# Retimed waits, 64-row products, masks on TensorE, a folded last feed-forward and idle transposes in an eight-core transformer layer

## The chip, the cores and the metric

One Trainium2 chip, eight cores, each running the same program on its own share, without talking to each other. The time is the device time of the slowest core, in microseconds.

## The reference

Input x is 2 x 2048 x 256 in this kernel's shapes (batch 2, `S` = 2048 tokens, `D` = 256). Four residual steps, each on a layer norm without scale:

```python
x = x + attn_a(ln(x))   # 16 heads of 64, linear: q (k^T v) / 8, then W_o
x = x + ffn(ln(x))      # ln(x) W^T + pooled(ln(x)) @ disha, pooled sums 4 groups of 64
x = x + attn_b(ln(x))   # 16 heads of 16, rotary, causal softmax, biases on q, k, v, o
x = x + ffn(ln(x))      # the same weights
```

Everything is f32. The linear attention is algebra on one matrix: with the Gram matrix G of ln(x), each head gives a product of W_k, G and W_v, and all heads together one 256 x 256 matrix M, so that attn_a(ln(x)) = ln(x) M. The feed-forward is one 256 x 256 matrix too (`weff`, the weights plus the tiled disha).

## The kernel before, in words

A core holds one batch of x (16 tiles of 128 tokens, 4 groups of 4 tiles) and computes keys and values for all of it, but queries and output for its own quarter only, 512 tokens (`OWN`), interleaved so that each core has the same causal work. All engines are programmed by hand; each engine's block is one list of instructions in order, tied by semaphores (`wait_ge`, `then_inc`). Nothing is planned at run time.

First part. For each group: statistics (VectorE, L637 to L650), root and normalisation (ScalarE), Gram matrix and transposes (TensorE, L1028 and L866). Then the small chain: t1 = G W_v (L1044), kv per head (L1061), u = kv W_o (L1069), M (L1078), each copied out of PSUM by ScalarE and VectorE. `kvT` holds two heads per 128 x 128 block with zeros beside them, so a product of u has 128 rows. Then a stream over the groups: x plus attention (L884 with `m_sb`), transposes, feed-forward (L884 with `weff`), the third norm (`third_norm` on ScalarE, `scale_and_shift` on VectorE, L650), transposes, keys, queries and values (L932, L938, L884 with `wqkvo`).

Keys and queries are rotated by VectorE (`swapped`, `sines`, `rotated`) and GpSimd (`cosines`; for groups 2 and 3 also `sines` and `rotated`), and split in three bf16 parts `hml`: `high` and `middle` (ScalarE), `rest` between them, `low` (GpSimd). SP spreads the parts by DMA into `kst` and `qst`, 96 rows a head (six products of parts). Rows 96 and 97 hold the negated row maxima as two bf16 numbers, so that the scores leave TensorE with their maximum subtracted.

Second part. A query's maximum comes from "maxima tiles": four heads of 32 rows by up to 512 keys (L959), reduced by VectorE (L719, or with the mask added, L716). 160 such tiles and a few other items (`rows`, `back`, `ctx`, `wo`, `turn`, `ffn`) pass through a ring of PSUM banks in the order `MAX_ORDER`: TensorE fills (`bank_of_maxima`), VectorE empties. The first 20 tiles and `rows` of block 0 stand before the loop (EARLY, FIRST, SECOND), all others beside its steps (`BESIDE`, written by `maxima_plan` from due steps per block).

The loop has 96 steps in 8 blocks (two halves of 256 queries, four units of four heads): 8 key tiles per block in half 0, 16 in half 1. A step: scores (L1002), exponential (ScalarE, L606), for key tiles on the diagonal a masking by GpSimd (`hide_future`, L429), weighted values (L1018, `weigh`), two steps behind. TensorE works in pairs of steps. At a block's end the sum is copied out, transposed and divided ("back"). Block maxima are negated, split in bf16 parts (L756, L758, L760), transposed (L965), copied (L721) and sent to `qst` by SP (L318).

The end: the last block's values are transposed, become `ctxT` (L613), and go twice through `wo` (L1147, feature-major, added to `x3T`; then token-major, added to `xo`, L855); the feed-forward of `x3T` (L884 with `weff`) is scaled and added (L843) after the statistics of `xo`, and stored.

## Time and profile before

| | us |
|---|---|
| median of 3 runs | 274.81 (274.15 to 275.77) |
| the profiled execution, its own time | 273.4 |
| its span (slowest core, core 0) | 271.6 |
| spans of the eight cores | 268.6 to 271.6 |
| PE, DVE, ACT, POOL busy | 236.4, 178.8, 133.0, 75.9 |
| mean granted TensorE clock | 0.962 |

PE is TensorE, PEld its weight loads, DVE VectorE, ACT ScalarE, POOL GpSimd, SP the queue that issues DMAs. Busy time is summed over the span; it says little by itself, since the stages have different limits. An L number is a line of the kernel; a helper's line (L884, L866) serves several stages, told apart by the tensors named. Tensors that share a region carry the region's name: `region_p` is the rotation's work space and the probabilities, `region_k` the first part's weights and later `kst`, `region_t` the transposed activations, `region_r` the rotary table and later `xo` and `vals`. A product of f32 shows as two records.

### The profile page before, as it was taken

How to read it: one execution, taken by the hardware profiler on the slowest of the kernel's cores; microseconds unless marked ns; L12 is line 12 of the kernel's file. 1: busy time of each engine (PE TensorE's matmuls, PEld its weight loads, DVE VectorE, ACT ScalarE, POOL GpSimd, SP SyncE). 2: the span in 40 equal slices, each digit the busy share in tenths (PEclk: the TensorE clock that was granted, in tenths of full speed). 3: DMA queues.
4: the chain of work that ended last, by engine and by line, in shares of the span. 5: the costliest groups of instructions: out<-in, count | busy, mean ns of one | idle time of the engine just before them, and what ended most of it. 6: DMA issues, size and time to landing. Idle time of an engine off the chain costs nothing.

```text
span 271.6 us, 6355 instructions; the slowest of 8 cores (268.6 to 271.6 us)
## 1 busy us (share of the span) xinstructions
PE 236.4 (87%) x2417; PEld 158.1 (58%) x2417; DVE 178.8 (66%) x466; ACT 133.0 (49%) x218; POOL 75.9 (28%) x100
## 2 busy tenths in 40 slices
PE   0999999999999897798496989899999999889964
PEld 0896587888677564544153545465565555556543
DVE  3531330688647979858989799779899899043124
ACT  3683120033663554844326344466575676744640
POOL 4001000000041526749938323261222221210200
PEclk9999999999999999999777799799999999999989
DMA  5999920000001928503904661000000000000011
GB/s 160 271 306 353 329 95 1 19 0 2 1 0 32 207 52 197 93 0 84 208 3 110 148 114 27 4 2 2 3 3 2 3 4 2 1 2 1 2 39 39
DMA packets 21071, 19.86 MB, mean 73 GB/s; under 512 B 7986, under 2 KB 20018, under 8 KB 20914
## 3 DMA queue, kind: packets, MB, share of 16 engines
q1 hardware_dynamic: 21042, 19.46, 28.0%
q8 instruction: 20, 0.33, 0.5%
q14 instruction: 9, 0.07, 0.1%
HBM read 10.37 MB, written 0.52 MB: 40 GB/s over the span
## 4 chain that ended last, share of the span: by engine, by line
PE 58%; DVE 19%; ACT 8%; issue 5%; POOL 4%; DMA 3%; SPq 1%; POOLq 0%; DVEq 0%; ACTq 0%
PE ps L884 11%; PE ps L1002 10%; PE ps L959 9%; PE ps L1018 7%; DVE pm L719 7%; PE ps L1028 5%; PE ps L866 4%; PE ps L1044 3%; PE ps L1078 3%; DVE ps L716 2%; DMA qst<-hml 2%; ACT region_p L606 2%; PE ps L938 2%; DVE region_p L692 2%; ACT hml L504 1%
## 5 line engine op out<-in xcount | busy, mean ns | idle before, releaser
L606 ACT ACTIVATE region_p<-ps 128x1024 f32<-128x1024 f32 (+3 forms) x96 | 69.2, 773 | 53.9 <-PE ps L1002 53.6
L719 DVE TENSOR_REDUCE pm<-ps 128x1 f32<-128x512 f32 x96 | 62.6, 686 | 10.7 <-PE ps L959 9.5
L959 PE MATMUL ps<-region_k,qst 96*32 96x512 bf16 (+3 forms) x640 | 49.1, 368 | 12.7 <-DMA qst<-hml 5.8
L429 POOL TENSOR_TENSOR region_p<-region_p,seen 128x128 int32<-128x128 int32 x64 | 28.6, 456 | 87.1 <-ACT region_p L606 87.1
L1002 PE MATMUL ps<-qst,region_k 98*128 98x256 bf16 (+7 forms) x384 | 40.1, 248 | 1.9 <-ACT region_p L606 1.7
L1018 PE MATMUL ps<-region_p,vu 128*17 128x256 f32 (+7 forms) x768 | 40.7, 332 | 0.5 <-ACT region_p L606 0.4
L1002 PEld LDWEIGHTS ps<-qst,region_k 98*128 98x128 bf16 x384 | 30.3, 100 | 13.4 <-ACT region_p L606 6.1
L959 PEld LDWEIGHTS ps<-region_k,qst 96*32 96x32 bf16 x640 | 14.6, 96 | 31.9 <-DVE pm L716 16.5
L716 DVE CUSTOM_DVE_ANT_0 ps<-ps,masks 128x128 f32<-128x128 f32 (+1 forms) x64 | 31.0, 495 | 3.2 <-PE ps L959 2.9
L1018 PEld LDWEIGHTS ps<-region_p,vu 128*17 128x17 f32 x768 | 20.7, 100 | 16.8 <-issue 3.2
L381 POOL TENSOR_TENSOR region_p<-region_p,region_r 128x1024 f32<-128x1024 f32 x4 | 9.4, 2358 | 68.0 <-ACT region_p L488 68.0
L884 PE MATMUL ps<-wqkvo,region_t 128*128 128x256 f32 x80 | 20.4, 397 | 0.1
L1028 PE MATMUL ps<-region_k 128*128 128x256 f32 (+1 forms) x64 | 13.8, 379 | 7.1 <-ACT region_k L520 7.1
L884 PEld LDWEIGHTS ps<-wqkvo,region_t 128*128 128x128 f32 x80 | 15.0, 197 | 3.3 <-issue 1.0
L1028 PEld LDWEIGHTS ps<-region_k 128*128 128x128 f32 x64 | 12.0, 226 | 8.4 <-issue 7.0
L456 ACT ACTIVATE region_p<-ps 128x512 f32<-128x512 f32 x16 | 8.6, 587 | 15.0 <-PE ps L866 14.9
L884 PE MATMUL ps<-m_sb,region_p 128*128 128x256 f32 x64 | 14.4, 380 | 0.6 <-DVE m_sb L786 0.6
L932 PE MATMUL ps<-region_t,wqkvo 128*128 128x512 f32 x32 | 14.8, 599 | 0.0
L884 PE MATMUL ps<-weff,region_p 128*128 128x256 f32 x64 | 14.5, 380 | 0.0
L884 PEld LDWEIGHTS ps<-m_sb,region_p 128*128 128x128 f32 x64 | 12.0, 190 | 2.5 <-ACT m_sb L545 1.0
L884 PEld LDWEIGHTS ps<-weff,region_p 128*128 128x128 f32 x64 | 11.9, 190 | 1.9 <-issue 0.4
L410 POOL TENSOR_TENSOR hml<-region_p,hml 128x1280 bf16<-128x1280 f32 x4 | 10.5, 2614 | 7.4 <-ACT hml L511 7.2
(112 smaller groups left out, 285.1 us busy)
## 6 DMA issues: line engine op xcount, KB each, us to landing
region_k<-hml SPq DMA_DIRECT2D x24, 256.0 KB, 3.5
region_r<-in_rope SPq DMA_DIRECT2D x1, 2048.0 KB, 15.4
x<-in_x SPq DMA_DIRECT2D x3, 512.0 KB, 9.3
qst<-hml SPq DMA_DIRECT2D x24, 64.0 KB, 3.1
region_k<-in_wvT_a SPq DMA_DIRECT2D x1, 1024.0 KB, 14.6
region_k<-in_wkT_a SPq DMA_DIRECT2D x1, 1024.0 KB, 15.4
region_k<-in_woT_a SPq DMA_DIRECT2D x1, 1024.0 KB, 15.8
region_k<-in_wq_a SPq DMA_DIRECT2D x1, 1024.0 KB, 17.8
```

The source lines that it names most:

```text
L410: pool.tensor_tensor(hml[:, 2, :, :], kc[g % 2], hml[:, 1, :, :], ALU.subtract).then_inc(low_ok, 1)
L429: pool.tensor_tensor(tile, tile, seen[:, :].unsqueeze(1).to_broadcast([P, HG, OT]), ALU.mult).then_inc(hid_ok, 1)
L606: act.activation(prob[:, s % SLOTS_P, :, off:], ps[:, bank:bank + 2, :].rearrange("p b (h t) -> p (b h) t", t=QB)[:, :, off:], ACT.Exp, sc ...
L716: dve.tensor_tensor_reduce(bank[:, 0:keys], bank[:, 0:keys], mask_q[:, GTOK - keys:], 1.0, 3 * NEG, ALU.add, ALU.max, to).then_inc(mx_done, 1)
L719: dve.tensor_reduce(to, bank, AX.X, ALU.max).then_inc(mx_done, 1)
L866: last = pe.transpose(ps[:, bank, (2 * c + t) * P:(2 * c + t + 1) * P], tile_of(2 * half + t)[:, c * P:(c + 1) * P], ident[:, :])
L884: last = pe.matmul(ps[:, bank, (j % 2) * D:(j % 2 + 1) * D], lhsT[:, c, j * P:(j + 1) * P], w[:, c, :], start=(c == chunks[0]), stop=(c == ...
L932: last = pe.matmul(ps[:, bank, :], wk[:, c, n * P:(n + 1) * P], xt[:, c, :], start=(c == 0), stop=(c == KC - 1))
L959: last = pe.matmul(ps[h * COLS:(h + 1) * COLS, bank, 0:keys], qst[0:KROWS, u * HG + h, (j * GT + a) * OT:(j * GT + a + 1) * OT], kst[0:KRO ...
L1002: last = pe.matmul(to[:, off:], kst[:, u * HG + h, kb * P:(kb + 1) * P], qst[:, u * HG + h, half * QB + off:(half + 1) * QB], start=True, ...
L1018: last = pe.matmul(ps[h * COLS:h * COLS + VW, OV, off:QB], vu[:, kb, u * HG + h, :], prob[:, s % SLOTS_P, h, off:], start=(kb == 0), stop= ...
L1028: last = pe.matmul(ps[:, KB + c, c * P:D], tile[:, c * P:(c + 1) * P], tile[:, c * P:D], start=(g == 0 and j == 0), stop=(g == GROUPS - 1 ...
```

## The change

It touches many places; they fall into these parts.

- `first_pair`: tiles 0 and 1 of group 0 get their own deviation, reciprocal, shift and normalisation.
- t1 goes to banks 2, 3, 6, 7 and no longer waits for the last transposes' copies; `kvT` has no zeros, and u takes 16 products of 64 x 64; `wq_a` comes in four transfers; M is computed in two halves, and the stream's first matmul waits for the first alone.
- `scale_and_shift(3, g)` for g of 2 and 3 is four `tensor_scalar` of one column.
- On VectorE `rest(1)` is gone (now GpSimd's) and `seen` stands earlier; on ScalarE `keys(2)` stands before `middle(1)`, `middle(2)` before the loop, `high(3)` a step later; on GpSimd `sines(3)` and `rotated(3)` stand at steps 2, 4 and 6; `keys_queries_values(3, n)` stands before its maxima tiles. The rows of block 0 are sent from ScalarE's queue.
- Diagonal maxima tiles of j < 2 are masked by four added matmuls (identity by `hide_q`).
- Block maxima: one reduce, a transpose of f32, a copy to bf16 and one scalar_tensor_tensor that makes the two parts.
- The plan orders unit 0's and 1's tiles of j = 2 and 3 differently: 50 instead of 44 maxima tiles stand up to step 17.
- The last unit's second chunk of W_o times `weff` is made at steps 88 and 89 (`wo_ffn`), the known part of the last feed-forward after step 90, and the end needs no `x3T` sum.
- `idle_turns`: four transposes of the identity into bank 1, at three places of the end.

```diff
-        t for u in range(UNITS) for j in (2, 3) for t in tiles_of(u, j)]
+        t for t in tiles_of(0, 2) + tiles_of(1, 2)[:8] + tiles_of(0, 3) + tiles_of(1, 2)[8:] + tiles_of(1, 3)] + [
+        t for u in (2, 3) for j in (2, 3) for t in tiles_of(u, j)]
...
+    at[FOLD_STEP].append(("wo turned", 1))
+    at[FOLD_STEP + 1].append(("wo ffn", 1))
...
+            if s == 2:
+                sines(3)
+            if s in (4, 6):
+                rotated(3, slice(s // 2 - 2, s // 2 - 1))
+            if s == 8:
...
+        act.wait_ge(pair_var, 1)
+        act.activation(sd[:, e, 0:2], mv[:, e, 0:2, 1], ACT.Sqrt, bias=eps[:, 0:1]).then_inc(pair_sd, 1)
+        act.wait_ge(pair_nb, 1)
+        for j in range(2):
+            act.activation(xn1[:, 0, j, :], x[:, j, :], ACT.Identity,
+                           bias=nb[:, e, j:j + 1], scale=rs[:, e, j:j + 1]).then_inc(xn_ok, 1)
...
+        keys(2)
         middle(1)
-        keys_queries(2)
+        queries(2)
...
+        keys(3)
+        queries(3)
         high(2)
-        values(3)
+        act.wait_ge(mx_done, MAX_INDEX["rows", 0] + 1)
+        for h in range(HG):
+            act.dma_start(qst[KROWS:SROWS, h, 0:QB], m_row[:, 0, h * OT:(h + 1) * OT]).then_inc(m_first, 16)
+        values(3, (0,))
+        middle(2)
+        values(3, (1,))
...
+            if ln == 3 and g >= 2:
+                for j in range(GT):
+                    last = dve.tensor_scalar(nb[:, e, j:j + 1], mv[:, e, j, 0:1], rs[:, e, j:j + 1], -1.0, ALU.mult, ALU.mult)
+                last.then_inc(nb_ok, 1)
...
-                if c == j:
-                    keys = (a + 1) * P
+                keys = (a + 1) * P if c == j else GTOK
+                if c == j and j >= 2:
                     dve.tensor_tensor_reduce(bank[:, 0:keys], bank[:, 0:keys], mask_q[:, GTOK - keys:], 1.0, 3 * NEG,
                                              ALU.add, ALU.max, to).then_inc(mx_done, 1)
                 else:
-                    dve.tensor_reduce(to, bank, AX.X, ALU.max).then_inc(mx_done, 1)
+                    dve.tensor_reduce(to, bank[:, 0:keys], AX.X, ALU.max).then_inc(mx_done, 1)
...
-                dve.tensor_copy(m_row[:, item[1], :], bank[0:2 * JA, 0:P // 2].bitcast(BF16)).then_inc(mx_done, 1)
+                n = item[1]
+                dve.tensor_copy(m_high[:, :], bank[0:2 * JA, 0:P]).then_inc(high_ok, 1)
+                dve.wait_ge(high_ok, n + 1)
+                dve.scalar_tensor_tensor(m_row[:, n, :], m_high[:, :], take[:, 0:1], bank[0:2 * JA, 0:P],
+                                         ALU.mult, ALU.add).then_inc(mx_done, 1)
...
-            dve.tensor_reduce(nm[:, n, :], pm[:, n, :, :], AX.X, ALU.max, negate=True).then_inc(nm_ok, 1)
-            dve.wait_ge(nm_ok, 3 * n + 1)
-            dve.tensor_copy(nmb[:, n, 0, :], nm[:, n, :]).then_inc(nm_ok, 1)
-            dve.wait_ge(nm_ok, 3 * n + 2)
-            dve.tensor_tensor(nmb[:, n, 1, :], nm[:, n, :], nmb[:, n, 0, :], ALU.subtract).then_inc(nm_ok, 1)
+            dve.tensor_reduce(nm[:, n, :, :], pm[:, n, :, :].unsqueeze(1).to_broadcast([P, 2, JA, GROUPS]), AX.X, ALU.max,
+                              negate=True).then_inc(nm_ok, 1)
...
-        dve.wait_ge(wo_ok, 1)
         for t in range(2):
-            to = x3T[:, :, QB + t * P:QB + (t + 1) * P]
-            dve.tensor_tensor(to, ps[:, TB, :].rearrange("p (c t) -> p c t", c=KC)[:, :, t * P:(t + 1) * P], to,
-                              ALU.add).then_inc(x3_ok, 1)
-        dve.wait_ge(wo_ok, 2)
-        dve.tensor_tensor(xo[:, 2:4, :], ps[:, TB + 1, :].rearrange("p (t d) -> p t d", t=2), xo[:, 2:4, :], ALU.add).then_inc(x3_ok, 1)
-        dve.wait_ge(x3_ok, 3)
+            dve.wait_ge(wo_ok, t + 1)
+            dve.tensor_tensor(xo[:, 2 + t, :], ps[:, TB + t, t * D:(t + 1) * D], xo[:, 2 + t, :], ALU.add).then_inc(x3_ok, 1)
+        dve.wait_ge(x3_ok, 2)
         statistics(CLOSE, lambda j: xo[:, j, :], range(2, 4), CLOSE * GT + 2)
-        finish(1, lambda t: ps[:, MB + t, t * D:(t + 1) * D])
+        finish(1, lambda t: ps[:, YB, t * D:(t + 1) * D])
...
+            if g == 0:
+                pe.wait_ge(m_act, 1)
+                pe.matmul(ps[:, TB, 0:D], xnT1[:, 0, 0:P], m_sb[:, 0, :], start=True, stop=False)
+                pe.wait_ge(m_dve, 1)
+                pe.matmul(ps[:, TB, 0:D], xnT1[:, 1, 0:P], m_sb[:, 1, :], start=False, stop=True)
...
+                if c == j and j < 2:
+                    for h in range(HG):
+                        last = pe.matmul(ps[h * COLS:(h + 1) * COLS, bank, a * P:keys], ident_b[:, 0:OT], hide_q[:, :],
+                                         start=False, stop=True)
...
+                last = pe.transpose(ps[0:2 * JA, bank, 0:P], nm[:, n, :, :].rearrange("p o n -> p (o n)"), ident[:, :])
...
+                elif what == "wo turned":
+                    for c in range(KC):
+                        last = pe.transpose(ps[:, bank, c * P:(c + 1) * P], wo[:, KC - 1, c * P:(c + 1) * P], ident[:, :])
+                elif what == "wo ffn":
+                    for c in range(KC):
+                        last = pe.matmul(ps[:, bank, 0:D], wo_turned[:, c * P:(c + 1) * P], weff[:, c, :],
+                                         start=(c == 0), stop=(c == KC - 1))
...
-            for r in range(4 * n, 4 * n + 4):
-                last = pe.matmul(ps[:, r // 2, (r % 2) * D:(r % 2 + 1) * D], kvT[:, r, :], woT_a[:, r, :], start=True, stop=True)
-                if r % 2 == 1:
-                    last.then_inc(u_ok, 1)
-        pe.wait_ge(wq_in, 16)
+            for i in (2 * n, 2 * n + 1):
+                for part, heads in enumerate(((0, 2), (3, 1))):
+                    for to, head in enumerate(heads):
+                        rows, r = slice(head % 2 * DKA, (head % 2 + 1) * DKA), 2 * i + head // 2
+                        last = pe.matmul(ps[to * DKA:(to + 1) * DKA, 2 * part + n, (i % 2) * D:(i % 2 + 1) * D],
+                                         kvT[rows, r, :], woT_a[rows, r, :], start=True, stop=True)
+                    if i % 2 == 1:
+                        last.then_inc(u_ok, 1)
...
+        for c in range(KC):
+            for i, r in enumerate((0, 1, 4, 5, 2, 3, 6, 7)):
+                if c == 0 and i % 2 == 0:
+                    pe.wait_ge((u_act, u_dve)[i // 2 % 2], i // 4 + 1)
                 last = pe.matmul(ps[:, KB + c, 0:D], wq_a[:, r, c * P:(c + 1) * P], u_sb[:, r, :],
-                                 start=(r == 0), stop=(r == PAIRS - 1))
-        last.then_inc(m_ok, 1)
-        pe.wait_ge(m_act, 1)
-        pe.wait_ge(m_dve, 1)
+                                 start=(i == 0), stop=(i == PAIRS - 1))
+            last.then_inc(m_ok, 1)
...
+            if s == PARTIAL_STEP:
+                pe.wait_ge(mx_done, MAX_INDEX["wo turned", 1] + 1)
+                for t in range(2):
+                    for c in range(KC):
+                        pe.matmul(ps[:, YB, t * D:(t + 1) * D], x3T[:, c, QB + t * P:QB + (t + 1) * P], weff[:, c, :],
+                                  start=(t == 0 and c == 0), stop=False)
...
+        def idle_turns():
+            for _ in range(IDLE_TURNS):
+                pe.transpose(ps[:, 1, 0:P], ident[:, :], ident[:, :])
         for s in range(len(STEPS) - PV_LAG, len(STEPS)):
             weigh(s)
+        idle_turns()
         bank_of_maxima(("back", len(BLOCKS) - 1))
+        idle_turns()
 
 
         pe.wait_ge(mx_done, len(MAX_ORDER))
         transposes(0, 1, lambda j: vals[:, j, :], range(KC - 1, KC)).then_inc(c_tr, 1)
+        idle_turns()
         pe.wait_ge(c_sb, 1)
-        for c in range(KC):
-            last = pe.matmul(ps[:, TB, c * QB:(c + 1) * QB], wo[:, KC - 1, c * P:(c + 1) * P], ctxT[:, KC - 1, QB:],
-                             start=True, stop=True)
-        last.then_inc(wo_ok, 1)
-        for j in range(2, 4):
-            last = token_major(j, TB + 1, ctxT, wo, range(KC - 1, KC))
-        last.then_inc(wo_ok, 1)
-        for j in range(2, 4):
-            pe.wait_ge(x3_ok, j - 1)
-            token_major(j, MB + j % 2, x3T, weff).then_inc(ff_ok, 1)
+        for t in range(2):
+            token_major(2 + t, TB + t, ctxT, wo, range(KC - 1, KC)).then_inc(wo_ok, 1)
+        for t in range(2):
+            last = pe.matmul(ps[:, YB, t * D:(t + 1) * D], ctxT[:, KC - 1, QB + t * P:QB + (t + 1) * P], wo_ffn,
+                             start=False, stop=(t == 1))
+        last.then_inc(ff_ok, 1)
```

## Rows read from the trace of the kernel before

**Rows 1.** Busy time by stretch: engine busy (x instructions), granted clock, DMA share, GB/s.

```profile
46.20:70.00 23.80, 23.72 (x120) 20.67 (x120) 17.87 (x60) 5.45 (x13) 0.00 (x0) 1.00 0.03 6
125.00:161.00 36.00, 27.43 (x399) 15.05 (x398) 31.73 (x85) 15.78 (x24) 23.56 (x25) 0.81 0.53 114
180.40:219.20 38.80, 38.09 (x622) 21.93 (x620) 35.13 (x86) 25.62 (x35) 9.56 (x17) 1.00 0.01 2
```

**Rows 2.** Order of time: start, us, engine, line, operation, and idle before; block maxima.

```profile
132.24 0.54 DVE L758 CAST nmb<-nm 128x8 bf16<-128x8 f32 x1
132.72 2.87 POOL L400 TENSOR_TENSOR region_p<-region_p 128x1280 f32<-128x1280 f32 x1
132.81 2.80 DVE L760 TENSOR_TENSOR nmb<-nm,nmb 128x8 bf16<-128x8 f32 x1
...
143.86 2.50 DVE L760 TENSOR_TENSOR nmb<-nm,nmb 128x8 bf16<-128x8 f32 x1
...
158.78 0.17 DVE L760 TENSOR_TENSOR nmb<-nm,nmb 128x8 bf16<-128x8 f32 x1
```

**Rows 3.** Order of time, the third norm's shift on VectorE and GpSimd beside it.

```profile
65.51 0.16 DVE L650 SCALAR_TENSOR_TENSOR nb<-mv,rs 128x4 f32<-128x4 f32 x1
...
91.28 2.35 POOL L381 TENSOR_TENSOR region_p<-region_p,region_r 128x1024 f32<-128x1024 f32 x1 [8.54 <-ACT region_p L488]
...
91.65 1.99 DVE L650 SCALAR_TENSOR_TENSOR nb<-mv,rs 128x4 f32<-128x4 f32 x1
...
106.95 2.10 DVE L650 SCALAR_TENSOR_TENSOR nb<-mv,rs 128x4 f32<-128x4 f32 x1
```

**Rows 4.** Order of time, the first group.

```profile
4.38 0.75 DVE L643 BATCH_NORM_STATS2 st<-x 128x6 f32<-128x256 f32 x2
...
7.07 5.46 PE L1028 MATMUL ps<-region_k 128*128 128x256 f32 x16 [7.07 <-ACT region_k L520]
...
13.62 2.78 PE L1028 MATMUL ps<-region_k 128*128 128x256 f32 x16
```

**Rows 5.** Order of time, TensorE in the small chain.

```profile
25.09 7.11 PE L1044 MATMUL ps<-region_k 128*128 128x512 f32 x16 [0.66 <-ACT region_p L456]
...
32.99 2.08 PE L1061 MATMUL ps<-region_k 128*64 128x64 f32 x64
...
35.00 3.72 PE L1069 MATMUL ps<-region_k 128*128 128x256 f32 x16
...
46.24 7.15 PE L884 MATMUL ps<-m_sb,region_p 128*128 128x256 f32 x32 [0.61 <-DVE m_sb L786]
```

**Rows 6.** Order of time, two of the steps that are moved.

```profile
104.66 1.16 PE L938 MATMUL ps<-region_t,wqkvo 128*128 128x128 f32 x8 [1.25 <-ACT region_p L484]
...
122.17 2.67 SPq L318 DMA_DIRECT2D qst<-m_row  x4
```

**Rows 7.** VectorE's groups by line and form: busy us, mean ns, idle before.

```profile
L719 DVE TENSOR_REDUCE pm<-ps 128x1 f32<-128x512 f32 x96 | 62.6, 686 | 10.7 <-PE ps L959 9.5
...
L716 DVE CUSTOM_DVE_ANT_0 ps<-ps,masks 128x512 f32<-128x512 f32 x16 | 11.1, 696 | 1.4 <-PE ps L959 1.4
...
L716 DVE DVE_READ_ACCUMULATOR2_ANT pm<- 128x1 f32 x64 | 8.9, 140 | 0.0
...
L705 DVE TENSOR_TENSOR region_p<-region_p,hml 128x1280 f32<-128x1280 f32 x2 | 3.0, 1493 | 2.7 <-ACT hml L504 2.7
```

**Rows 8.** Order of time, TensorE in two of the last pairs of steps.

```profile
255.44 0.73 PE L1002 MATMUL ps<-qst,region_k 98*128 98x256 bf16 x8
...
257.17 0.70 PE L1002 MATMUL ps<-qst,region_k 98*128 98x256 bf16 x8 [0.28 <-ACT region_p L606]
257.80 0.74 PE L1018 MATMUL ps<-region_p,vu 128*17 128x256 f32 x16
```

**Rows 9.** Order of time in the tail.

```profile
262.61 2.07 PE L1147 MATMUL ps<-region_t,wqkvo 128*128 128x256 f32 x4 [0.56 <-ACT region_t L613]
...
266.18 0.69 DVE L855 TENSOR_TENSOR region_r<-ps,region_r 128x512 f32<-128x512 f32 x1 [0.71 <-PE ps L884]
```

**Rows 10.** Busy time and granted clock of one microsecond of the tail.

```profile
263.00:264.00 1.00, 1.00 (x3) 0.78 (x3) 0.00 (x0) 0.00 (x0) 0.00 (x0) 0.50 0.50 168
```

174 lines of the change are left out of this document (103 added, 71 removed).

## The prediction

> **What bounds the kernel now.** I read the busy time by stretch first, with the granted clock in the same row [rows 1]: from 46 to 70 us TensorE is busy 23.72 of 23.80 us, from 180 to 219 us TensorE 38.09 and VectorE 35.13 of 38.8 us, but from 125 to 161 us TensorE only 27.43 of 36 us, at a mean clock of 0.81, while VectorE shows 31.73. That third stretch is where time lies. The order of time shows why [rows 2]: VectorE's L760, 128x8 elements, takes 0.17 us undisturbed, but 2.80 and 2.50 us where GpSimd works on region_p (its L400 runs from 132.72 for 2.87 us). VectorE was not busy there, it was held, and TensorE's bank ring waited for it. The same happens to L650 [rows 3]: 0.16 us alone, 1.99 and 2.10 us beside GpSimd's L381 of 2.35 us. So the bound is a chain TensorE-ScalarE-VectorE up to 125 us, VectorE (with GpSimd holding it) to 161 us, TensorE and VectorE together to 230 us, and after that TensorE, ScalarE and the serial end.
>
> The sum is made against the profiled execution: span 271.6 us, time 273.4 us, so 1.8 us lie outside the span. The median of the runs shown, 274.8 us, is 1.4 us above that execution; I add these 1.4 us at the end.
>
> **The change, part by part.**
>
> *Start (first_pair).* Tiles 0 and 1 get statistics, root, reciprocal and shift of their own, instead of waiting for the second half of group 0, whose statistics start at 4.38 us [rows 4]. That removes two BATCH_NORM_STATS (0.75 us) and their two small aggregates from in front of the first normalisation: the first Gram matmul goes from 7.07 to about 6.1 us. Group 0 runs at half the later rate (5.46 us for 16 records against 2.78 us); if the moment of the faster rate does not move with the start, only half is gained. Later groups follow, because their input is there when TensorE comes. Bounds 0.4 to 1.1, taken 0.9 us.
>
> *Small product chain.* t1 goes to free banks, so the 0.66 us wait for ScalarE [rows 5] goes; TensorE then waits for the flip alone: 0.6 us. u: 8 products of 128 rows become 16 of 64 rows by 64 columns in four corners of the array, 32 records instead of 16. Now 16 records of 256 columns take 3.72 us, 0.23 us each. If four corners run together 32 records cost 8 x 0.23 = 1.9 us; if only the two column halves do, 16 x 0.23 = 3.7 us, no change; if none, 7.4 us. L1061's 64 records of 64 columns take 2.08 us, 0.033 each, against a quarter of 0.23 = 0.058: column halves do run together. Row halves are not in the trace. I take 1.6 us gained, the nearest being that independent tiles overlap at all; bounds 1.8 gained to 3.7 lost, the last excluded by L1061, so 0. The Trainium skill, "TensorEngine Tiling (Array Packing)", section Available Configurations, has a 64x64 mode of four independent tiles; the trace agrees with that for columns, no row here shows it for rows. By that rule the four corners overlap, the 1.9 us case. The m product computes its first half first, so its copy and one matmul of the next stage replace the 0.61 us wait before L884: 0.4 us. The four wq_a transfers carry the same bytes and are due some 5 us after they land now; nothing. Together 0.9 + 0.6 + 1.6 + 0.4 = 3.5 us. From 46 to 70 us TensorE is full, so it keeps this and adds nothing; `seen` moves into a gap of VectorE.
>
> *Third norm of groups 2 and 3.* One scalar_tensor_tensor with two SBUF inputs becomes four tensor_scalar of one column. Undisturbed about 0.1 to 0.15 us each, 0.5 us; the held 1.99 and 2.10 us go, if the new form isn't held. Then xn3 of group 2 is ready 1.4 us earlier, and turn_third(2) with it. Next, keys(2) ahead of middle(1) on ScalarE removes TensorE's 1.25 us wait before L938 [rows 6], and rest(1), 1.5 us a time as VectorE's L705 [rows 7], goes to GpSimd (up to 2.9 us there by L400 of rows 2, mostly behind ScalarE's keys(2)), which lets after_ffn(3) start earlier. At turn_third(3) that sums to about 3.0 us. Part is given back: K(3) now stands ahead of FIRST's tiles, so TensorE waits some 0.5 us for turned_third(3), and the four rows of block 0 are issued from ScalarE, 2.67 us of its queue by SP's row [rows 6], ahead of values(3) and middle(2), which are due before the first exponentials. I take 2.0 us; bounds 0.3 (VectorE held as before) to 3.2.
>
> Here a rule speaks against the change. The row shows a 128x8 CAST with one input that took 0.54 us [rows 2], against 0.17 us for L760's equally small instruction undisturbed, while GpSimd worked. The Trainium skill, "SBUF — State Buffer", section Who interferes with whom, says that copy, cast and tensor_scalar can enter a two-port mode and are then blocked by a GpSimd instruction. The cast agrees. By the rule tensor_scalar would be held as well, and these 2.0 us would be near 0.3 us.
>
> *Block maxima (rows).* CAST and L760 leave VectorE's SBUF side: now one reduce, a transpose of f32, a copy out of PSUM and a scalar_tensor_tensor with one input in PSUM. No row shows that last form beside GpSimd; those reading PSUM (L719, L716) show 0.69 us throughout, so I take no hold. It removes 2.80 - 0.17, 2.50 - 0.17 and 0.37 us, 5.3 us in all, in a stretch where VectorE ends last; and one VectorE instruction less per block, 7 x 0.2 = 1.2 us less. What is late next there is VectorE's own tiles, 0.6 us each. Bounds 3.5 to 8.
>
> *Mask by TensorE.* On the 32 diagonal tiles with j < 2, 18 of them in the loop, custom plus accumulator read becomes a plain reduce. 512 columns: 696 against 686 ns, and 140 ns of accumulator read that partly overlaps [rows 7]. So 0 to 2 us, taken 0.5 us. Four more matmuls of 128 columns, about 0.1 us, lie beside VectorE there.
>
> *Plan and GpSimd order.* Tiles move from half 1 to steps 0 to 23 (50 instead of 44 tiles up to step 17). With VectorE bounding both, neutral. GpSimd's sines(3) and rotated(3) move to steps 2, 4 and 6, about 3 and twice 1.5 us by L381 and L400 [rows 2, 3], each in front of a hide_future; a pair of steps has 4 to 6 tiles there, 2.5 to 3.7 us, so they nearly fit. SP issues group 3 later by as much; its first tile is needed only at step 17. Loop together: 5.3 + 1.2 + 0.5 = 7.0 us.
>
> *End.* The fold adds TensorE work before the last steps: 2 transposes 0.3, 4 records 0.9, 8 records 1.9, so 3.0 us. The last pairs start 1.73 us apart with 0.70 + 0.74 us of matmuls [rows 8]: 0.3 us free in each, 4 pairs hide 1.2, and 1.8 us show. In the tail the first addition needed L1147 and L884 and began at 266.18 [rows 9]. It now needs 4 records after 262.61 us: at the rate seen there (2.07 / 4) 2.1 us and a last addition of 0.42 us, done at 265.1 instead of 266.9 us, 1.8 us gained; at full rate (0.23) 2.9 us. The granted clock is 0.50 from 263 to 264 us [rows 10], the 1.2 GHz level. The idle turns raise TensorE's activity before it; 4 transposes cost about 0.5 us and end inside the copies they stand beside (0.6 us gaps), so nothing if the clock is full. Half-way, 2.3 us gained, net 0.5 us; bounds 1.1 gained to 0.9 lost.
>
> Sum: 3.5 + 2.0 + 7.0 + 0.5 = 13.0 us. 273.4 - 13.0 + 1.4 = **261.8 us**.
>
> **Rivals.**
> 1. *The shift is still held* (tensor_scalar waits for GpSimd), or u's rows do not overlap. The cast speaks for the first, the single column against it. Costs 1.7 or 1.6 us: 263.4, both 265.1 us.
> 2. *GpSimd becomes the wait of the loop's start.* cosines(3), low(2), then sines(3) stand ahead of the hides; if weigh waits for them, 3 to 4 us of the 5.3 us return: 265.5 us. For it: GpSimd is busy 23.56 of 36 us [rows 1]. Against: the same work stood ahead of the first hide before.
> 3. *More than the parts.* With no stalls the clock keeps full rate from 125 to 161 us (0.81 now) and both rings run smoother: 3 to 4 us more, 258 us.
> 4. *Slower: TensorE at its low rate in the loop's first part.* Place: 125 to 161 us, with more tiles and mask matmuls. Its 27.43 us at 0.81 are about 22 us at full rate, 44 us at half. If the clock stayed low throughout, the stretch would take 44 instead of about 29 us: 15 us lost, 276.8 us. It decides from some 14 us of loss, that is almost the whole stretch; the rows show it low only after gaps that go away.
> 5. *The parts do not meet the path*: the loop's gain is eaten by TensorE, as in 180 to 219 us. Then 3.5 + 2.0 + 2.0: about 267 us.
>
> **Chances.** Forecast 0.48 (own range 259.5 to 263.5), rival 1 0.18, rival 2 0.10, rival 3 0.12, rival 5 0.09, rival 4 and the like 0.03. 8 in 10 lie from 256.8 to 267.0 us. A measurement of this kernel can tell about 0.5% from no change; faster by more 0.96, within 0.01, slower 0.03.
>
> **What would show it.** First Gram matmul near 6.1 us; u's matmuls near 2 us; the start of the attention with m_sb 3.5 us earlier; the shift's tensor_scalar short beside GpSimd; the first L606 5 to 6 us earlier, at 122 to 123 us; no VectorE instruction of few elements above 0.5 us after it; the last maxima tile some 12 us earlier; clock 1.00 in the tail. Wrong if the loop's gain is under 3.5 us, or if 64-row matmuls show 0.12 us a record.

## The result and the profile after

The changed kernel takes 263.56 us (median of 6 runs, 262.53 to 265.28), against 274.8 us for the kernel before, run beside it: a ratio of 0.960, 95% interval 0.956 to 0.964, so 11.0 us or 4.0% less. The prediction was 261.8 us with a range from 256.8 to 267.0. The profiled execution has its own time 263.7 us and a span of 261.9 us on core 3, 9.7 us less than the 271.6 us before. Some executions run slower on a whole die, whatever the kernel, and ratios are taken between executions without that.

TensorE's order of time in the first part of the changed kernel (start, us, engine, line, operation, count, and in brackets the idle time before it), core 3:

```profile
33.41 1.96 PE L1149 MATMUL ps<-region_k 64*64 64x256 f32 x32
...
42.31 0.59 PE L971 MATMUL ps<-m_sb,region_p 128*128 128x256 f32 x2
...
106.06 1.04 PE L929 MATMUL ps<-ident,xn 128*128 128x128 f32 x8
108.49 1.96 PE L1000 MATMUL ps<-region_t,wqkvo 128*128 128x512 f32 x4 [1.39 <-ACT vu L527]
```

The 32 records of u take 1.96 us where 16 took 3.72 [rows 5]. The attention with m_sb starts at 42.31 us, 3.9 us ahead of 46.24 [rows 5]. This gain of the first part was forecast at 3.5. From then on one has to look at VectorE and GpSimd, same kernel and core:

```profile
87.94 2.38 POOL L406 TENSOR_TENSOR region_p<-region_p,region_r 128x1024 f32<-128x1024 f32 x1 [8.54 <-ACT region_p L519]
88.32 0.58 DVE L708 TENSOR_SCALAR nb<-mv,rs 128x1 f32<-128x1 f32 x4
...
102.68 0.57 DVE L708 TENSOR_SCALAR nb<-mv,rs 128x1 f32<-128x1 f32 x4
...
118.75 3.15 ACTq L622 DMA_DIRECT2D qst<-m_row  x4
...
125.26 1.51 ACT L650 ACTIVATE region_p<-ps 128x1024 f32<-128x1024 f32 x2 [0.98 <-PE ps L1080]
...
129.11 0.21 DVE L827 TENSOR_REDUCE nm<-pm 128x16 f32<-128x64 f32 x1
132.69 0.28 DVE L784 CAST m_high<-ps 16x128 bf16<-16x128 f32 x1 [0.89 <-PE ps L1037]
133.00 0.34 DVE L787 SCALAR_TENSOR_TENSOR m_row<-m_high,take,ps 16x128 bf16<-16x128 bf16 x1
```

The four one-column instructions take 0.58 us together although GpSimd's L406 starts before them and ends after them; the old single one took 1.99 us there [rows 3]. No instruction of the block maxima is held any more (0.21, 0.28, 0.34 us for the 2.80 and 2.50 of [rows 2]). But the first exponential stands at 125.26 us, 3.46 us earlier than before (128.72), a little less than the start's 3.93 us. On the mean of the eight cores it stands 2.3 us earlier, since four of them have a stretch at a low clock ahead of it, shown next.

**One program, two speeds.** What follows needs a look at all eight cores, because the metric is the slowest of them and they run the same program on data of the same size. The spans and clocks of four of them:

```profile
core 0: 261.5 us, clock 0.993
core 3: 261.9 us, clock 0.987
core 4: 258.5 us, clock 0.996
core 7: 259.3 us, clock 1.000
```

Core 7 first (its windows by two microseconds: width, busy time and instructions of PE, PEld, DVE, ACT, POOL, then the granted clock, DMA share, GB/s), then core 0 in the same stretch; below each, two rows of TensorE's order of time:

```profile
102.00:104.00 2.00, 0.67 (x16) 0.24 (x16) 1.68 (x9) 1.15 (x4) 2.00 (x1) 1.00 0.85 241
104.00:106.00 2.00, 2.00 (x18) 1.70 (x11) 2.00 (x3) 1.98 (x4) 2.00 (x2) 1.00 0.98 259
...
103.33 0.35 PE L1027 MATMUL ps<-region_k,qst 96*32 96x384 bf16 x4 [1.61 <-DVE pm L781]
104.05 1.99 PE L947 MATMUL ps<-wqkvo,region_t 128*128 128x256 f32 x8
```

```profile
102.00:104.00 2.00, 0.41 (x12) 0.20 (x16) 1.42 (x9) 1.15 (x5) 2.00 (x1) 1.00 0.93 257
104.00:106.00 2.00, 2.00 (x13) 1.41 (x14) 2.00 (x3) 1.98 (x4) 2.00 (x2) 0.65 1.13 239
106.00:108.00 2.00, 2.00 (x7) 1.54 (x6) 0.48 (x1) 0.95 (x2) 2.00 (x3) 0.50 0.99 186
...
103.59 0.35 PE L1027 MATMUL ps<-region_k,qst 96*32 96x384 bf16 x4 [1.60 <-DVE pm L781]
104.30 3.54 PE L947 MATMUL ps<-wqkvo,region_t 128*128 128x256 f32 x8
```

Both cores wait for VectorE in the same place for 1.6 us. Behind it core 7 keeps the clock, and core 0 goes down to 0.50, the 1.2 GHz level: eight records of L947 take 3.54 us there and 1.99 us on core 7. So a gap of TensorE has two prices, its own length and, on some cores, a stretch at the low level behind it. What makes one core fall and the other not stays open. I therefore read each run in three distances per core: the start S of the products with m_sb, from S to the first exponential of block 4 (the first of half 1), and from there to the end of the span. Worked out from the order of time of all eight cores of each profiled run:

| | S, mean | S to block 4, mean (lowest to highest) | block 4 to end, mean |
|---|---|---|---|
| before | 45.8 | 133.3 (132.8 to 134.2) | 91.3 |
| changed | 42.2 | 128.9 (127.8 to 130.3) | 89.4 |
| difference | 3.6 | 4.4 | 1.9 |

In the changed kernel S to block 4 is 127.8 us on the three cores without a low stretch (4, 6 and 7; I call such cores undisturbed) and 129.4 to 130.3 us on the other five (cores 0, 1, 2 and 5 are low once, at 104 to 108 us, core 3 twice, between 129 and 161 us). From the first exponential to block 4 the seven cores that are not low there take 44.83 to 44.85 us, core 3 takes 47.33. Before, all eight cores were low in that distance, at a mean clock of 0.83 to 0.87, and took 50.3 to 51.7 us. With distances at an equal clock the small edits can be told apart, where the ratios, with their ±0.4%, can't.

### The profile page after: what moved, and what is told of

It reads as the page before. It is cut to its first block, busy times and chain, and to the rows that moved or that the text cites. A ratio compares the mean times of both kernels' runs of the same rounds, so it can differ in the third digit from the quotient of the medians.

```text
span 261.9 us, 6655 instructions; the slowest of 8 cores (258.5 to 261.9 us)
## 1 busy us (share of the span) xinstructions
PE 235.5 (90%) x2579; PEld 156.9 (60%) x2579; DVE 168.8 (64%) x434; ACT 133.0 (51%) x219; POOL 79.2 (30%) x104
## 4 chain that ended last, share of the span: by engine, by line
PE 61%; DVE 22%; ACT 8%; issue 4%; DMA 3%; POOL 1%; SPq 0%; POOLq 0%; DVEq 0%; ACTq 0%
PE ps L1080 11%; PE ps L947 11%; PE ps L1027 10%; PE ps L1096 9%; DVE pm L781 9%; PE ps L1106 3%; PE ps L929 3%; DMA x<-in_x 3%; PE ps L1159 3%; PE ps L1120 3%; DVE region_p L746 2%; PE ps L1000 1%; ACT xn L502 1%; DVE region_p L758 1%; ACT region_p L650 1%
## 5 line engine op out<-in xcount | busy, mean ns | idle before, releaser
L781 DVE TENSOR_REDUCE pm<-ps 128x1 f32<-128x512 f32 (+2 forms) x128 | 76.3, 633 | 15.4 <-PE ps L1027 12.9
L1027 PE MATMUL ps<-region_k,qst 96*32 96x512 bf16 (+3 forms) x640 | 50.0, 360 | 8.1 <-DVE pm L781 6.3
L1096 PE MATMUL ps<-region_p,vu 128*17 128x256 f32 (+7 forms) x768 | 39.7, 326 | 0.5 <-ACT region_p L650 0.4
L1080 PE MATMUL ps<-qst,region_k 98*128 98x256 bf16 (+7 forms) x384 | 38.9, 244 | 1.2 <-ACT region_p L650 1.0
L406 POOL TENSOR_TENSOR region_p<-region_p,region_r 128x1024 f32<-128x1024 f32 x4 | 9.5, 2364 | 42.4 <-ACT region_p L519 42.4
L947 PE MATMUL ps<-wqkvo,region_t 128*128 128x256 f32 x80 | 19.8, 389 | 0.2
L778 DVE CUSTOM_DVE_ANT_0 ps<-ps,masks 128x128 f32<-128x128 f32 (+3 forms) x32 | 15.7, 490 | 1.5 <-PE ps L1027 1.2
L1106 PEld LDWEIGHTS ps<-region_k 128*128 128x128 f32 x64 | 11.5, 218 | 8.6 <-issue 6.1
L947 PEld LDWEIGHTS ps<-wqkvo,region_t 128*128 128x128 f32 x80 | 14.3, 190 | 3.5 <-issue 1.2
L1000 PE MATMUL ps<-region_t,wqkvo 128*128 128x512 f32 x32 | 14.7, 598 | 1.4 <-ACT vu L527 1.4
L947 PE MATMUL ps<-weff,region_p 128*128 128x256 f32 x64 | 14.5, 380 | 0.0
L947 PE MATMUL ps<-m_sb,region_p 128*128 128x256 f32 x60 | 13.4, 379 | 0.0
L947 PEld LDWEIGHTS ps<-weff,region_p 128*128 128x128 f32 x64 | 11.9, 190 | 1.9 <-issue 0.4
L947 PEld LDWEIGHTS ps<-m_sb,region_p 128*128 128x128 f32 x60 | 11.3, 190 | 1.5
L435 POOL TENSOR_TENSOR hml<-region_p,hml 128x1280 bf16<-128x1280 f32 x4 | 11.5, 2864 | 2.5 <-ACT hml L542 2.5
```

Source lines behind the costliest of these rows:

```text
L406: pool.tensor_tensor(kc[g % 2][:, :, 0:GTOK], kf[:, :, 0:GTOK], rope[:, 0:1, cols].to_broadcast([P, KC, GTOK]), ALU.mult).then_inc(cos_ok, 1)
L435: pool.tensor_tensor(hml[:, 2, :, :], kc[g % 2], hml[:, 1, :, :], ALU.subtract).then_inc(low_ok, 1)
L778: dve.tensor_tensor_reduce(bank[:, 0:keys], bank[:, 0:keys], mask_q[:, GTOK - keys:], 1.0, 3 * NEG, ALU.add, ALU.max, to).then_inc(mx_done, 1)
L781: dve.tensor_reduce(to, bank[:, 0:keys], AX.X, ALU.max).then_inc(mx_done, 1)
L947: last = pe.matmul(ps[:, bank, (j % 2) * D:(j % 2 + 1) * D], lhsT[:, c, j * P:(j + 1) * P], w[:, c, :], start=(c == chunks[0]), stop=(c == ...
L1000: last = pe.matmul(ps[:, bank, :], wk[:, c, n * P:(n + 1) * P], xt[:, c, :], start=(c == 0), stop=(c == KC - 1))
```

## The experiments

Times are compared by ratio to the kernel before, run on the same chip beside each (274.0 to 276.8 us); the changed kernel is 0.960. The first four runs share the chip with the 276.8 us, where the low stretches are more and longer in every kernel, so there above all the cores' distances count. A ratio's difference of 0.01 is 2.7 us. Where two ratios are compared, each has ±0.4% or so.

**The order of K(3) and the first maxima tiles.** The tiles stand ahead of the keys again:

```diff
-            keys_queries_values(3, (n,))
             for item in FIRST[0:4] if n == 0 else FIRST[2 + 2 * n:4 + 2 * n]:
                 bank_of_maxima(item)
+            keys_queries_values(3, (n,))
```

> The changed kernel with one order undone: before the loop each pair of FIRST's maxima tiles stands ahead of keys or queries of group 3 again. Theory A (the order of K(3) gave back the gain): after turn_third(3), now at 106.1 us, TensorE waits 1.39 us before K(3) and VectorE stands 4.4 us without a tile; with tiles first that wait is filled, the first exponential comes 1 to 2 us earlier than 125.3 us, and the time is 261.6 to 262.6 us. Theory B (the last wait before the loop is the rows of block 0, issued from ScalarE over 3.15 us): the first exponential stays within 0.4 us of 125.3 and the time within 0.5 us of 263.6.

Measured: 264.81 us, 0.958 [0.952, 0.964]; neither theory came. The slowest core's first exponential came at 128.67 us, 3.4 us later than core 3's of the changed kernel, but its S was 0.5 us later, and it was low from 109.5 to 116.5 us, where core 3 of the changed kernel was not (four records of L1000 take 3.78 us for 1.96). Core 0, not low before block 4, takes 83.3 us from S to the first exponential and 128.2 us to block 4, the two best cores 82.9 and 127.7; in the changed kernel these are 82.9 to 83.0 and 127.8. So the old order would not have brought the third norm's gain back. From the first exponential to block 4 seven of the eight cores take 44.85 us, as above: the loop's first half takes up nothing of a later first exponential.

What held it shows in the first tile behind turn_third(3), in the kernel before (core 0), in this run (core 5) and in the changed kernel (core 4):

```profile
113.10 0.47 PE L959 MATMUL ps<-region_k,qst 96*32 96x512 bf16 x8
...
110.12 0.47 PE L1027 MATMUL ps<-region_k,qst 96*32 96x512 bf16 x8 [1.78 <-DMA qst<-hml]
...
109.45 0.46 PE L1027 MATMUL ps<-region_k,qst 96*32 96x512 bf16 x8
```

Behind S these are 66.9, 66.9 and 68.1 us. In this run the tile waits 1.7 to 2.2 us on every core, by the profile for the DMA of `qst` from `hml`, and stands where it stood before: turn_third(3) came 2.0 us earlier, the split queries did not. The changed kernel spends that time on K(3).

**The third norm's shift** as one scalar_tensor_tensor again:

```diff
-            if ln == 3 and g >= 2:
+            if ln == 9 and g >= 2:
```

> The changed kernel with the third norm's shift of groups 2 and 3 as one scalar_tensor_tensor again. Theory A (the single-column form escapes GpSimd and this reaches the loop): both shifts are held about 2 us again in place of 0.58, the first exponential comes 1.0 to 2.5 us later than 125.3, time 264.6 to 266. Theory B (what it gains is given back before the loop, because K(3) waits for something else): the shifts are held, turn_third(2) and turn_third(3) are later by 1 to 2 us, but the first exponential by under 0.5 us, time 263.4 to 264.1.

Measured: 265.4 us, 0.961 [0.956, 0.967]. L711 is held again, 1.98 and 1.76 us on core 0. By the ratio it costs nothing that can be told, but by cores it does: four cores ran at clock 1.00 throughout and all took 129.2 us from S to block 4, where the undisturbed cores of the changed kernel took 127.8. It is there at the first exponential already (84.4 us from S for 82.9 to 83.0), as theory A had it. The edit is worth 1.4 us on such a core. The slowest core hides it, since in the changed kernel that one had lost 2.5 us by its clock.

**The block maxima** as before, the rest changed:

```diff
-            dve.tensor_reduce(nm[:, n, :, :], pm[:, n, :, :].unsqueeze(1).to_broadcast([P, 2, JA, GROUPS]), AX.X, ALU.max,
-                              negate=True).then_inc(nm_ok, 1)
+            dve.tensor_reduce(nm[:, n, :], pm[:, n, :, :], AX.X, ALU.max, negate=True).then_inc(nm_ok, 1)
+            dve.wait_ge(nm_ok, 3 * n + 1)
+            dve.tensor_copy(nmb[:, n, 0, :], nm[:, n, :]).then_inc(nm_ok, 1)
+            dve.wait_ge(nm_ok, 3 * n + 2)
+            dve.tensor_tensor(nmb[:, n, 1, :], nm[:, n, :], nmb[:, n, 0, :], ALU.subtract).then_inc(nm_ok, 1)
...
```

> The changed kernel with the block maxima made as before (reduce, cast, tensor_tensor in SBUF, transpose of bf16, one copy). Theory A (this edit carries the loop's gain, whatever GpSimd does when): cast and tensor_tensor are held by sines(3), rotated(3) or rest(3) for 2 to 5 us in all, time 266.5 to 269.5. Theory B (GpSimd's new order already keeps its long instructions away from the block maxima): no holds above 0.5 us, one VectorE instruction more per block, time 263.8 to 265.

Measured: 276.53 us, 1.000 [0.996, 1.003]: the whole gain is gone, 10.8 us, theory A's mechanism at more than twice its size. VectorE's order of time in that kernel, slowest core:

```profile
117.58 2.60 DVE L825 CAST nmb<-nm 128x8 bf16<-128x8 f32 x1
120.22 2.26 DVE L827 TENSOR_TENSOR nmb<-nm,nmb 128x8 bf16<-128x8 f32 x1
...
146.06 2.42 DVE L825 CAST nmb<-nm 128x8 bf16<-128x8 f32 x1
```

and its windows there and behind, columns as above:

```profile
120.00:125.00 5.00, 2.38 (x13) 1.44 (x17) 4.14 (x5) 0.00 (x0) 3.13 (x3) 0.62 0.51 135
...
135.00:140.00 5.00, 4.84 (x61) 2.51 (x58) 4.08 (x10) 1.30 (x2) 3.90 (x5) 0.50 0.02 4
...
150.00:155.00 5.00, 4.73 (x61) 2.33 (x53) 3.74 (x8) 1.68 (x3) 3.31 (x3) 0.50 0.29 80
```

Held time adds up to 2.60 + 2.26 + 2.42 us less some 0.5, 6.8 us. S to block 4 grew by 11.5 us (to 140.4 on the mean). I put the rest of that down to the clock, 0.93 on the mean over that distance for 0.99; the two were not measured apart. S and block 4 to end are as in the changed kernel (42.5, 89.0 us). That the new kernel needs this edit more than the old one did (next run) has a reason in the trace: by its other edits block 0's maxima now fall beside GpSimd's `rest(2)` (from 117.55 us, 2.60 us) and `cosines(3)` (from 120.11, 2.34), where in the kernel before the two instructions took 0.17 us each.

**The block maxima alone**, put into the kernel before:

> The kernel before with one part of the change alone: block maxima by one reduce, a transpose in f32, a copy to bf16 and one scalar_tensor_tensor that makes both parts. Forecast's term for it: 5.3 us of held VectorE instructions and 1.2 us of one instruction less a block, 6.5 us in all, bounds 3.5 to 8. Theory A (the term is this edit's own): 268 to 271.5 us for 274.8, ratio 0.976 to 0.988, block 4 starting 3 to 5 us earlier than in the kernel before (180.4 us), no VectorE instruction of few elements above 0.5 us after the first score. Rival B (undoing it in the changed kernel lost the whole 10.8 us because the new order of GpSimd and of ScalarE, and the masks on TensorE, depend on it; alone it gives less): ratio 0.988 to 0.996. Rival C (it carries nearly the whole gain by itself): ratio 0.960 to 0.972.

Measured: 271.84 us, 0.989 [0.985, 0.993], 3.0 us, rival B; block 4 at 179.61 for 180.44 us. On the mean of the cores S to block 4 is 0.9 us shorter and block 4 to end 1.4 us. No block-maxima instruction is held, but TensorE's order of time shows what is late in its place:

```profile
134.06 0.24 PE L967 MATMUL ps<-region_k,qst 96*32 96x128 bf16 x4 [0.27 <-DVE pm L722]
136.97 1.48 PE L1025 MATMUL ps<-region_p,vu 128*17 128x256 f32 x16 [2.67 <-POOL region_p L435]
```

and GpSimd's, same kernel:

```profile
130.96 2.62 POOL L416 TENSOR_TENSOR hml<-region_p,hml 128x1280 bf16<-128x1280 f32 x1
133.54 2.88 POOL L406 TENSOR_TENSOR region_p<-region_p 128x1280 f32<-128x1280 f32 x1
136.38 1.69 POOL L435 TENSOR_TENSOR region_p<-region_p,seen 128x128 int32<-128x128 int32 x4
```

L406 is `rotated(3)`, L435 the first `hide_future`. The first weigh waits for the hide, which waits behind `rotated(3)`. In the kernel before the same two waits ended together. Its held instruction let go at 135.61 us [rows 2], and TensorE's order of time has the next maxima tile and the first weigh 0.1 us apart. (The profile puts the tile's wait down to a DMA, but VectorE's own rows begin again at 135.53, and with the new block maxima the tile comes at 134.06 us.)

```profile
136.20 0.30 PE L959 MATMUL ps<-region_k,qst 96*32 96x128 bf16 x4 [3.58 <-DMA qst<-hml]
136.31 1.48 PE L1018 MATMUL ps<-region_p,vu 128*17 128x256 f32 x16
```

Taking one away uncovers the other.

**Block maxima and GpSimd's order together**, put into the kernel before (`rest(3)` and `high(3)` stand a step later too):

```diff
-        sines(3)
         low(2)
-        rotated(3)
...
+            if s == 2:
+                sines(3)
+            if s in (4, 6):
+                rotated(3, slice(s // 2 - 2, s // 2 - 1))
...
```

> The kernel before with two parts of the change: the new block maxima, and GpSimd's sines(3) and rotated(3) at steps 2, 4 and 6 (rest(3) and high(3) a step later). The new block maxima alone gave 0.989 [0.985, 0.993], 3.0 us, and there TensorE waited 2.67 us for GpSimd at the first weigh. Theory A (each edit takes away one of two waits that end at the same time, so that they pay together): 265 to 269 us for 274.8, ratio 0.965 to 0.980, first weigh 3 us or more before 136.3 us, less half clock between 130 and 160 us. Rival B (the wait for GpSimd is made good later): ratio 0.985 to 0.991, as with the new block maxima alone.

Measured: 269.3 us, 0.981 [0.977, 0.986], 5.1 us; the size lies just outside theory A's range, its mechanism is there. The first weigh stands 3.4 us earlier than before:

```profile
132.90 0.85 PE L1027 MATMUL ps<-region_p,vu 128*17 128x256 f32 x16
```

S to block 4 is 129.7 us on the mean, against 132.3 with the block maxima alone and 133.3 before: 0.9 us for the first edit, 2.6 for the second on top of it.

**GpSimd's order undone** in the changed kernel:

> The changed kernel with GpSimd's sines(3) and rotated(3) (2.35 and 0.72 us, and 2.87 us) ahead of the loop again instead of at steps 2, 4 and 6. Theory A (this move, priced at nothing in the forecast, carries part of the gain: in the kernel before, the first hide_future stood behind rotated(3) and ended at 137.2 us, so TensorE's first weigh came at 136.3 us whatever VectorE did): first weigh 2.5 to 5 us later than the changed kernel's 130.8 us, with a stretch of half clock behind it, block 4 3 to 6 us later than 172.6 us, ratio 0.968 to 0.982. Rival B (the forecast's: the move is neutral, its time hidden): ratio 0.958 to 0.962. Rival C (first weigh later, but the first half of the loop makes it good, as it did with a first exponential 3.4 us later): first weigh 2.5 us or more later, block 4 less than 1.5 us later, ratio 0.960 to 0.966.

Measured: 265.64 us, 0.969 [0.964, 0.975], 2.6 us lost. On the slowest core the first weigh stands at 134.18 for 130.84 us and waits 1.39 us for GpSimd; block 4 is at 174.75. Two cores kept the clock at 1.00; their first weigh stands 1.5 us later behind S, and block 4 too, at 129.3 us for 127.8. The others took 130.4 to 132.1. So the move, which the forecast priced at nothing, is worth 1.5 us by its wait; that the other 1 us of the ratio is the clock's is my reading of the six cores.

**Masks by VectorE again:**

```diff
...
-                if c == j and j < 2:
+                if c == j and j < 0:
...
-                if c == j and j >= 2:
+                if c == j:
```

> The changed kernel with the mask of the diagonal tiles of j < 2 added by VectorE again and without the four masking matmuls. Theory A (VectorE bounds the loop's first half): custom and accumulator read come back on 18 tiles of the loop, 0.05 to 0.15 us each, time 264.2 to 266. Theory B (TensorE's matmuls cost as much as VectorE's reduce saves): within 0.5 us of 263.6. Theory C (they cost more): 261.5 to 263.

Measured: 268.74 us, 0.971 [0.962, 0.980], 3.0 us lost for a forecast of 0.5, more than any of its theories. S to block 4 is 131.9 us on the mean, with a wide spread (129.6 to 135.9) and clocks from 0.92 to 0.97. No core ran undisturbed, so how much is VectorE's own time and how much the clock can't be told from this run; the two best cores, at 0.97 and 0.96, took 129.7 and 129.6 us.

**Each of u's products made twice:**

```diff
-                    for to, head in enumerate(heads):
+                    for to, head in 2 * list(enumerate(heads)):
```

> The changed kernel with each of u's 16 products of 64 x 64 made twice, the same values into the same place: 64 records for 32, so 3.7 to 3.9 us for 1.96, and the start of the attention with m_sb some 1.8 us later. It measures whether time lost or gained in the small chain reaches the end: two edits that moved the first exponential by 3.4 and 4.0 us left the end as it was. Theory A (TensorE is full from the chain to the third norm, and the loop's first half follows the stream's start, not its first exponential): block 4 1.6 to 2.0 us later than 172.6 us in its place after the first addition to x (128.0 us behind it in the changed kernel, then 127.7 to 128.4), ratio 0.965 to 0.969. Rival B (the first half of the loop takes it up): block 4 less than 0.7 us later, ratio 0.959 to 0.962, which would make the start's 3.5 us of the forecast worth little. Rival C (four corners repeat faster than their first pass, so the doubling costs under 1 us): u 2.0 to 3.0 us.

Measured: 265.07 us, 0.963 [0.961, 0.965]. TensorE on core 3:

```profile
33.40 3.73 PE L1149 MATMUL ps<-region_k 64*64 64x256 f32 x64
```

64 records take 3.73 us, 32 took 1.96, so rival C is out. By the ratio 0.8 us of the 1.8 are lost, which is neither theory. The kernel before beside it gave only two executions to compare with, 275.0 and 275.1 us. The cores settle it: five of them ran undisturbed and took 127.7 to 127.9 us from S to block 4, the same as the undisturbed cores of the changed kernel, and their spans are 260.9 to 261.7 us for 258.5 to 259.3, of which some 0.7 is a later S for other reasons (43.7 to 44.5 us for 41.4 to 42.1, and the doubling explains 1.8). Time in the small chain passes to the end in full. The ratio may show less because in the changed kernel's profiled execution five of eight cores had a low stretch ahead of block 4, and here only three. (The expectation's remark on two late first exponentials rests on cores that were low; on the others they had moved by 0.3 us at most with the tiles first and by 1.4 us with the old shift, and block 4 with them.)

**Without the idle transposes:**

```diff
-IDLE_TURNS = 4
+IDLE_TURNS = 0
```

> The changed kernel without its idle transposes of the identity, all else as it is. Changed kernel on the same chip: 0.960 of the time before. Theory A (the transposes keep TensorE's clock up, as the forecast's term for the end had it): without them the granted clock falls to 0.50 in some microseconds between the last weigh and the last feed-forward product, and the tail (end of the last weigh to the end of the span, 9.0 us in the changed kernel) grows by 0.6 to 1.2 us: 0.963 to 0.965. Rival B (the shorter tail has no gap in which the clock falls): clock stays at 1.00, tail 8.8 to 9.2 us, ratio 0.959 to 0.961. Rival C (the transposes themselves stand on the path and cost more than they give): tail shorter by 0.3 to 1 us, ratio 0.957 to 0.959.

Measured: 263.88 us, 0.962 [0.957, 0.967]. The tail of the slowest core, from the end of the last weigh, 252.22, to 262.1, is 9.88 us; in the changed kernel 252.88 to 261.9, 9.02. One window and two products of it:

```profile
254.90 2.02 PE L947 MATMUL ps<-wqkvo,region_t 128*128 128x256 f32 x4 [0.56 <-ACT region_t L657]
256.70 1.87 PE L1246 MATMUL ps<-xn,region_t 128*128 128x256 f32 x4
```

```profile
255.00:256.00 1.00, 1.00 (x3) 0.82 (x4) 0.00 (x0) 0.00 (x0) 0.00 (x0) 0.50 0.21 77
```

The same products of the changed kernel, and its transposes (L1230) before them:

```profile
254.82 0.60 PE L1230 MATMUL ps<-ident 128*128 128x128 f32 x4
255.55 1.13 PE L947 MATMUL ps<-wqkvo,region_t 128*128 128x256 f32 x4
256.51 1.03 PE L1246 MATMUL ps<-xn,region_t 128*128 128x256 f32 x4
...
255.00:256.00 1.00, 0.87 (x6) 0.61 (x5) 0.48 (x2) 0.47 (x1) 0.00 (x0) 1.00 0.00 0
```

Theory A holds on the slowest core: 0.86 us. In the run without them the clock falls to 0.50 in the tail on six of the eight cores; on cores 1 and 5 it stayed at 1.00 up to the last product, and block 4 to end took 89.4 us on core 5. In the changed kernel it falls there on none. The tail is 9.57 us on the mean of the cores without the transposes and 9.12 with them, so they are worth some 0.45 us on a mean core, too little for the ratios to tell (0.962 and 0.960).

**The end of the kernel before, with the idle transposes:** the lines that make `wo_ffn` and the known part at steps 88 to 90 are gone, and the last chunk goes through `wo` twice again.

> The changed kernel with the end of the kernel before (the last chunk of W_o feature-major, then token-major, a sum into x3T, the feed-forward after it; nothing of it made at steps 88 to 90), with the idle transposes kept where they are. In the changed kernel the last block takes 25.8 us to the end of the last weigh, and the tail 9.0 us; before 22.8 and 11.7. Theory A (the fold costs 3.0 us ahead of the last weigh and gives back 2.6 behind it, about even): last weigh 2.5 to 3.5 us earlier in its block (22.5 to 23.3 us), tail 10.3 to 11.7 us, ratio 0.957 to 0.962. Rival B (the idle transposes alone bring the tail's gain, the fold only costs): tail 9.0 to 10.2 us, ratio 0.949 to 0.955. Rival C (the fold is what pays): tail 11.7 us or more and the last block only 1 to 2 us shorter, ratio 0.964 to 0.970.

Measured: 261.19 us, 0.952 [0.948, 0.956], so 2.2 us faster than the changed kernel (1.9 us by block 4 to end: 87.5 for 89.4). Ratio and tail are those of rival B. The last weigh ends 22.81 us behind the last block's first exponential, for 25.82; the tail is 10.16 us for 9.02. The fold costs 3.0 us ahead of the last weigh and gives back 1.15 behind it. Before, with neither, the tail was 11.66 us: the idle transposes alone give 1.5 of the 2.6 us, and by the clock: in the kernel before with the new block maxima, which has no idle transposes, three cores kept 1.00 in the tail and took 10.2 to 10.5 us, the other five fell and took 11.5 to 12.2.

**The fold's first two items in block 6:**

```diff
-FOLD_STEP = FIRST_STEP[-1] + BACK_LAG + 4
-PARTIAL_STEP = FOLD_STEP + 2
+FOLD_STEP = FIRST_STEP[-1] - 6
+PARTIAL_STEP = FIRST_STEP[-1] + BACK_LAG + 4
...
```

> The changed kernel with the product of W_o's second chunk and weff made at steps 74 and 75, inside the seventh block, instead of 88 and 89, and the known part of the last feed-forward after step 88 instead of 90. Theory A (the fold's 3.0 us show because its 3.9 us of TensorE work stand among pairs of steps bound by TensorE, wherever they are put; only the wait of its two ring items goes): 0.958 to 0.961, the seventh block longer by what the eighth is shorter. Rival B (in the seventh block the ring and ScalarE leave more free time per pair): 0.5 to 1.5 us less, ratio 0.954 to 0.958.

Measured: 264.44 us, 0.963 [0.958, 0.968]. Theory A, with a ratio that can't be told from 0.960. Block 6 takes 18.75 us for 17.42, and the last block to the end of the last weigh 24.8 us for 25.82: what one block gains the other loses. TensorE is busy 17.85 us of the first and 22.48 us of the second.

**The fold ahead of the loop, its known part in the gaps.** The product of `wo` and `weff` is made ahead of the loop and copied by ScalarE; the four products of the known part stand one behind step 90 and three in place of the idle transposes (`known(i)` is one of them):

```diff
+        for c in range(KC):
+            last = pe.transpose(ps[:, TB, c * P:(c + 1) * P], wo[:, KC - 1, c * P:(c + 1) * P], ident[:, :])
+        last.then_inc(fold_ok, 1)
...
             weigh(s)
-        idle_turns()
+        known(1)
         bank_of_maxima(("back", len(BLOCKS) - 1))
-        idle_turns()
+        known(2)
...
         transposes(0, 1, lambda j: vals[:, j, :], range(KC - 1, KC)).then_inc(c_tr, 1)
-        idle_turns()
+        known(3)
```

> A candidate to beat both: the changed kernel with W_o's second chunk times weff made ahead of the loop, in banks that are free there and copied by ScalarE, and the known part of the last feed-forward as four single products, one behind step 90 and three where the idle transposes stood (which go). The fold as it stands costs 3.0 us ahead of the last weigh; without it the kernel was at 0.952 [0.948, 0.956]. Theory A (TensorE has free time ahead of the loop, and three of the four products fill the gaps of the tail and keep its clock up): last block 22.8 to 23.3 us to the end of the last weigh, tail 8.9 to 9.6 us at clock 1.00, ratio 0.947 to 0.952. Rival B (the products before the loop delay the first scores, and the clock falls in the tail without the idle transposes): tail 9.6 us or more at 0.50, ratio 0.952 to 0.960.

Measured: 260.4 us, 0.948 [0.945, 0.951], 3.2 us faster than the changed kernel, as theory A had it. It has the lowest time of all, but its interval overlaps that of the run without the fold. Its tail:

```profile
249.46 0.25 PE L1099 MATMUL ps<-region_p,vu 128*17 128x32 f32 x8 [0.17 <-POOL region_p L452]
249.64 0.70 PE L1216 MATMUL ps<-weff,region_t 128*128 128x256 f32 x2
250.34 0.41 PE L1044 MATMUL ps<-ident,region_r 128*128 128x128 f32 x2
250.58 0.60 PE L1216 MATMUL ps<-weff,region_t 128*128 128x256 f32 x2
251.37 0.44 PE L932 MATMUL ps<-ident,region_r 128*128 128x128 f32 x2 [0.19 <-DVE region_r L800]
251.65 0.60 PE L1216 MATMUL ps<-weff,region_t 128*128 128x256 f32 x2
252.37 1.13 PE L950 MATMUL ps<-wqkvo,region_t 128*128 128x256 f32 x4
```

L1216 is the known part. It fills the gaps as the transposes did, the clock is 1.00 in every window of the tail, and the last block takes 23.12 us to the end of the last weigh, the tail 9.01. Block 4 to end is 86.9 us on the mean, for 87.5 without the fold and 89.4 in the changed kernel. S to block 4 is 128.4 us on the mean, so the products ahead of the loop cost nothing that shows.

## Why the prediction was right, and where its steps were not

The time lies in the range, by a sum that was 3.3 us too high: 13.0 us forecast, 9.7 us of span measured. The 1.4 us added for the median, which the changed kernel doesn't show (263.56 us for the profiled 263.7), took back 1.5 of them. That is luck. The likeliest case's own range ended at 263.5, just below the 263.56 measured. Span against span, slowest core against slowest core:

| term | forecast | measured |
|---|---|---|
| start, to S | 3.5 | 3.9 |
| third norm, S to the first exponential | 2.0 | -0.5 |
| loop, first exponential to block 7 | 7.0 | 6.6 |
| end, block 7 to the end | 0.5 | -0.3 |

So the term that failed is the third norm's. By its steps:

*Start, 3.5 us.* Right: S stands 3.9 us earlier on the slowest cores, 3.6 us on the mean of eight. The first Gram matmul stands at 6.12 us (forecast 6.1), and u has its four corners at once: 0.061 us a record for 0.233. The Trainium skill, "TensorEngine Tiling (Array Packing)", section Available Configurations, lists four tiles of 64x64. The trace agrees: the 32 records take 1.96 us where four at a time at 0.233 give 1.9. The doubled products showed that this time reaches the end.

*Third norm, 2.0 us, "the first L606 5 to 6 us earlier".* The first exponential stands 3.46 us earlier. The shift itself was right: 0.58 and 0.57 us for four, not held, and 1.4 us by the first exponential on undisturbed cores. turn_third(3) starts 5.9 us earlier, 2.0 beyond the start's gain, where the sum had 3.0. The step that failed is what is given back behind it, priced at 1.0 us, which was 2.5: on core 3 from turn_third(3) to block 0's last maxima (L827 at 117.40 us) it takes 11.3 us, for 8.9 before, and from there to the first scores 7.2 for 7.0. So the rows of block 0, sent from ScalarE's queue (3.15 us of it), cost about 0.2 us, and the loss is ahead of them. There the forecast saw only K(3)'s wait. The run with the tiles first shows what else stands there: the first tile then waits for its split queries and stands at the same distance behind S as in the kernel before. In that order an earlier turn_third(3) could not bring it forward; in the changed kernel's, with K(3) between, the tile stands 1.2 us later still. Which step of the queries' rotation, splitting or DMA sets that moment was not tried. On four cores a further 1.6 us went to the clock behind the gap at 102 us.

Against the term stood a rule of the Trainium skill ("SBUF — State Buffer", Who interferes with whom), by which copy, cast and tensor_scalar can enter a mode in which GpSimd blocks them, when their operands meet its conditions. Here the 128x8 CAST was held, 2.60 and 2.42 us in the run with the old block maxima, and the 128x1 TENSOR_SCALAR was not, with GpSimd's L406 beside it all the time. The measurement decides for this form.

*Loop, 7.0 us.* Measured on the slowest cores: from S to the start of block 7, 190.88 us before (46.24 to 237.12) and 184.75 after (42.31 to 227.06), 6.1 us for the 9.0 us of this term and the third norm's together. From the first exponential on it is 6.6 us, near the 7.0, but only because core 3 was low twice: on the mean of the cores it is 7.9 us, on core 7, which wasn't low, 9.1 us. So on that core the return of the clock, which the forecast left to rival 3, comes on top. The sum was nearly right and its parts were not:

- The block maxima were priced at 6.5 us on the ground that each held microsecond is on the path. Alone they give 3.0, of which 0.9 lie between S and block 4. The step that failed is "in a stretch where VectorE ends last": in fact GpSimd's first hide ended last with it, and the trace of the kernel before says so (L400 until 135.6 us in [rows 2], the first weigh at 136.3 us). The prediction had this wait as rival 2, but argued from "the same work stood ahead of the first hide before" that it wouldn't bind. It did bind before.
- GpSimd's order was priced at nothing. It is worth 2.1 us on top of the block maxima in the kernel before (0.989 to 0.981) and 2.6 us when undone.
- The masks were priced at 0.5 us and cost 3.0 when undone, an unknown part of it clock.
- The plan was called neutral. In half 1 blocks 4 to 6 take 54.46 us for 56.68, 2.2 us less. The kernel before with the new block maxima takes 55.70 us there, so those account for 1.0 us in it. The other 1.2 is what the plan can account for: 67 maxima tiles stand in half 1 where there were 73. But the changed kernel with the old block maxima takes 54.13 us there, no more than with the new, so the plan may carry all of the 2.2. It was not undone alone.

The effects don't add, and undone one at a time they come to more than the whole: 10.8 + 2.6 + 3.0 us for the block maxima, GpSimd's order and the masks. My reading, not tested as such, is that each guards against the same thing, a gap of TensorE between 100 and 160 us and what the clock makes of it.

*End, 0.5 us gained.* Wrong in sign: 0.3 us lost. The tail gained 2.64 us (forecast 2.3), with the clock at 1.00 as forecast. The term that was mis-sized is the work that shows ahead of it: 1.8 us forecast, 3.0 measured. "0.3 us free in each of four pairs" counted gaps that are there only in the last three pairs. The added work (0.41, 1.13 and 1.96 us, 3.5 us for the 3.0 forecast) stands at steps 88 to 90, where TensorE is full.

*Rivals.* Rival 1 did not come (both its parts). Rival 2 is told above. Rival 3's clock came, its time did not: from 125 to 161 us seven cores have 1.00 and the slowest, core 3, has 0.91, but four of the seven are low at 104 to 108 us instead. Rivals 4 and 5 did not come.

## What to carry to other kernels

Before pricing a held or waiting instruction at its full length, look on every other engine for what becomes ready at the same moment: of two waits that ended within 0.1 us of each other, removing one brought 0.9 us of that stretch and removing the other as well 2.6 more. Where a kernel runs on several cores and the metric is the slowest, compare cores at an equal granted clock; a change of 1.4 us that no ratio showed was exact to 0.1 us there. And don't compare a moment on one core with the same moment on a core at another clock: that made a first exponential look 3.4 us later, which on cores that were not low had moved by 0.3 us at most. Filler work that keeps TensorE busy in a gap can be replaced by work that has to be done anyway, as the last run did.

## What the hardware showed that was not expected

- Eight cores with one program and the same 1.6 us wait: behind it the granted clock fell to 0.50 on core 0 and stayed at 1.00 on core 7, and this alone made 1.6 us between them at block 4 (129.5 and 127.8 us from S).
- Undisturbed cores agree to 0.2 us over 128 us, across kernels too: 127.75 to 127.92 us in the changed kernel, without the idle transposes, without the fold, and with u made twice.
- With four transposes of the identity in each of three gaps of about 0.6 us the clock stayed at 1.00 in the tail on all eight cores, up to the last product; without them it fell on six. With three single f32 products of 256 columns in their place it stayed too.
- Beside GpSimd a 128x8 CAST was held for 2.60 us and a 128x8 tensor_tensor for 2.26, four 128x1 tensor_scalar took 0.58 us together.
- 64 by 64 products of f32 ran four at a time: 32 records 1.96 us, 64 records 3.73.
